# Three heads per exp in two buffers of three banks, one accumulator bank per span, slice sums turned round, later keys and queries lifted by DMA

## The edit

- The score tiles go through six banks, three to a buffer; one exp instruction takes three tiles (128 x 1536), across the borders of steps: 171 of them in place of 256. The probabilities have 18 tiles in place of 12.
- Both groups of a span accumulate in one bank. The weights of a value matmul are 25 columns wide, with the nine columns of the head in the first or the last rows and zeros in the others; one turn of 128 x 512 and one reading per span in place of two.
- One bank is left for all the work under the steps, each piece waiting for the reading of the one before.
- For spans 1 to 3, keys and queries are no longer spread by matmuls and read by VectorE: the three bf16 parts are written to a DRAM tensor and read back into place by DMA (3 out, 12 in per span), into tiles that GpSimd has filled with the constant rows. Span 0 is spread as before.
- The slice sums take the token rows as weights and the slice weights as moving data: one matmul of 512 columns for each token tile in place of four of 66. Those of span 2 move from the tail into the loop. In the tail the norm is summed by matmuls of its own, and the division is done on the turned sums; four transposes and two VectorE operations fall away.
- Part of the first norm of the last eight token tiles moves to GpSimd and into the loop.

```diff
-PROBS = 6
+PROBS = 18
 LAG = 2
 VW = DH + 1
+GROUP_ROW = 2 * DH
+VM = GROUP_ROW + VW
+VS = GROUP_ROW + 2 * VW
+UNIT = 3
+SCORE_BUFS = 2
+PV_BANK, UNDER = 6, 7
...
+UNITS = -(-ATT_STEPS * HG // UNIT)
+def unit_tiles(u):
+    return range(UNIT * u, min(UNIT * (u + 1), ATT_STEPS * HG))
+def units_through(n):
+    return (HG * n + HG - 1) // UNIT + 1
...
-        vals = sb("vals", [P, TILES, H, VW])
+        vals = sb("vals", [P, TILES, HG, VS])
...
+            def parts_out(c, part):
+                sp.dma_start(parts_dram[c, part].rearrange("i d x t -> x (i d) t"), parts[:, c, part, :]
+                             ).then_inc(outs[part], 16)
+            def keys_in(c, slot, run):
+                sp.wait_ge(outs[run - 1], 16 * c)
+                for i in range(2):
+                    at = HALF * i + DH * slot
+                    sp.dma_start(Ks[at:at + DH * run, c, :, :].rearrange("p a t -> p (a t)"),
+                                 parts_dram[c, 0:run, i, :, 4:8].rearrange("a d x t -> a d (x t)")
+                                 ).then_inc(S[f"k_in{c}"], 16)
+            def queries_in(c, part, slot, run):
+                for i in range(2):
+                    at = HALF * i + DH * slot
+                    sp.dma_start(Qs[at:at + DH * run, c, :, :].rearrange("p a t -> p (a t)"),
+                                 parts_dram[c, part, i, :, 0:4].rearrange("d x t -> d (x t)").unsqueeze(0)
+                                 .to_broadcast([run, DH, HEAD_PAIRS * SPAN])).then_inc(S[f"q_in{c}"], 16)
+            sp.wait_ge(S["k_set"], 1)
+            for c in range(1, SPANS):
+                sp.wait_ge(S["p0_ok"], c)
+                parts_out(c, 0)
+                sp.wait_ge(S["mid_ok"], c + 1)
+                parts_out(c, 1)
+                sp.wait_ge(S["parts_ok"], c + 1)
+                parts_out(c, 2)
+                keys_in(c, 5, 1)
+                keys_in(c, 3, 2)
+                keys_in(c, 0, 3)
+                sp.wait_ge(S["q_set"], 1)
+                for part, slot, run in ((0, 0, 3), (1, 3, 2), (2, 5, 1)):
+                    queries_in(c, part, slot, run)
...
+            nc.gpsimd.tensor_copy(Ks[:, 1:SPANS, :, :].rearrange("p c a t -> p (c a t)"),
+                                  W["shift_one"].to_broadcast([P, (SPANS - 1) * HEAD_PAIRS * SPAN])
+                                  ).then_inc(S["k_set"], 1)
...
+            lo, m = 8, 8
+            pool.wait_ge(S["late_rs"], 1)
+            nc.gpsimd.tensor_tensor(h1[:, lo:, :], nat[:, lo:, P:P + V],
+                                    rs[:, 0, 0:m].unsqueeze(2).to_broadcast([P, m, V]), ALU.mult
+                                    ).then_inc(S["late_h"], 1)
...
+            nc.gpsimd.tensor_copy(Qs[:, 1:SPANS, :, :].rearrange("p c a t -> p (c a t)"),
...
-            def scores(n, pr):
+            def score_tile(m):
+                n, pr, i = m // HG, m // 2 % 2, m % 2
                 c, g, J = steps[n]
-                s = 2 * n + pr
-                pair = 2 * g + pr
-                if c == 0:
-                    pe.wait_ge(S["k_ok"], HEAD_PAIRS * (J // 4) + pair + 1)
-                if n == 0:
-                    pe.wait_ge(S["q_first"], 2)
-                elif n == first[2 * c + g]:
-                    pe.wait_ge(S["q_ok"], pr + 1 if c == 0 else 2 + HEAD_PAIRS * (c - 1) + pair + 1)
-                if s >= 2:
-                    pe.wait_ge(S["exp_done"], s - 1)
-                for i in range(2):
-                    rows = slice(HALF * i, HALF * i + HALF)
-                    t = mm(bank(2 * pr + i), Ks[rows, J // 4, pair, J % 4 * P:(J % 4 + 1) * P], Qs[rows, c, pair, :],
-                           start=True, stop=True)
+                pair = 2 * pr + g
+                if i == 0 or m % UNIT == 0:
+                    if c == 0 and J < 4:
+                        pe.wait_ge(S["k_ok"], 2 * g + pr + 1)
+                    elif c == 0 and J % 4 == 0:
+                        pe.wait_ge(S[f"k_in{J // 4}"], 16 * 6)
+                    if n == 0:
+                        pe.wait_ge(S["q_first"], 2)
+                    elif n == first[2 * c + g]:
+                        if c == 0:
+                            pe.wait_ge(S["q_ok"], pr + 1)
+                        else:
+                            pe.wait_ge(S[f"q_in{c}"], 16 * 6)
+                if m == 4:
+                    pe.wait_ge(S["k_ok"], HEAD_PAIRS)
+                rows = slice(HALF * i, HALF * i + HALF)
+                return mm(bank(m % 6), Ks[rows, J // 4, pair, J % 4 * P:(J % 4 + 1) * P], Qs[rows, c, pair, :],
+                          start=True, stop=True)
+            def scores(u):
+                if u >= SCORE_BUFS:
+                    pe.wait_ge(S["exp_done"], u - SCORE_BUFS + 1)
+                for m in unit_tiles(u):
+                    t = score_tile(m)
                 t.then_inc(S["scores"], 1)
...
             def values(n):
                 c, g, J = steps[n]
-                grp = 2 * c + g
                 if c == 0:
                     pe.wait_ge(S["v_ok"], J // 4 + 1)
-                if n == first[0]:
-                    pe.wait_ge(S["k_ok"], HEAD_PAIRS)
-                if n == first[grp] and grp >= 2:
-                    pe.wait_ge(S["att_norm"], grp - 1)
-                pe.wait_ge(S["exp_done"], 2 * n + 2)
+                if n == 0:
+                    pe.wait_ge(S["q_ok"], 2)
+                elif n == SPAN_STEPS * c:
+                    pe.wait_ge(S["osb_ok"], c)
+                pe.wait_ge(S["exp_done"], units_through(n))
                 if cornered(c, J):
                     pe.wait_ge(S["corner_done"], 2 * (g + 1))
                 for j in range(HG):
-                    s = (2 * n + j // 2) % PROBS
-                    t = mm(ps[32 * j:32 * j + VW, 6 + g, :], vals[:, J, HG * g + j, :], prob[:, s, j % 2, :],
-                           start=(n == first[grp]), stop=(n == last[grp]), skip_group_check=True)
+                    s = (HG * n + j) % PROBS
+                    t = mm(ps[32 * j:32 * j + VM, PV_BANK, :], vals[:, J, j, VW * g:VW * g + VM], prob[:, s, :],
+                           start=(n == SPAN_STEPS * c), stop=(n == SPAN_STEPS * c + SPAN_STEPS - 1),
+                           skip_group_check=True)
                 t.then_inc(S["pv_done"], 1)
...
-            def slice_sums(c, b, tiles=range(4)):
-                for s in tiles:
-                    if s == 0:
-                        pe.wait_ge(S["wT_ok"], 4 * c + 4 if c < SPANS - 1 else 4 * c)
-                    pe.wait_ge(S["w_ok"], 4 * c + s + 1)
-                    for a in range(4):
-                        t = mm(bank(b)[:, a * P:a * P + V + 2], wn[:, s, a * P:(a + 1) * P],
-                               xa[:, 4 * c + s, 0:V + 2], start=(s == 0 and a == 0), stop=(s == 3 and a == 3),
-                               skip_group_check=True)
+            def slice_sums(k):
+                s = k % 4
+                if s == 0:
+                    pe.wait_ge(S["wT_ok"], k + 4)
+                t = mm(bank(UNDER)[0:V + 2, :], xa[:, k, 0:V + 2], wn[:, s, :], start=(s == 0), stop=(s == 3))
...
             with pe.If(is_fast != 0):
+                u = 0
                 for n in range(ATT_STEPS + LAG):
-                    if n < ATT_STEPS:
-                        scores(n, 0)
+                    if u < UNITS:
+                        scores(u)
+                        u += 1
                     if n >= LAG:
                         values(n - LAG)
-                    if n < ATT_STEPS:
-                        scores(n, 1)
+                    while u < min(UNITS, units_through(n)):
+                        scores(u)
+                        u += 1
                     under(n)
-                turn(2 * SPANS - 1)
+                turn(SPANS - 1)
...
             c = SPANS - 1
-            slice_sums(c - 1, 5, [0])
-            att_turned(c, 0)
-            slice_sums(c - 1, 5, [1])
-            projection(c, 1)
-            slice_sums(c - 1, 5, [2, 3])
-            keep_clock(7, 10)
+            keep_clock(3, 4)
+            att_turned(c, 2)
+            projection(c, 3)
+            norms, sums = bank(1)[0:V + 2, :], bank(0)[0:V + 2, :]
+            pe.wait_ge(S["z_read"], c)
+            mm(norms, W["norm_pick"][0:V + 2, :], zsum[:, :], start=True, stop=False)
+            mm(sums, ident[0:V + 2, 0:V + 2], zsum[:, :], start=True, stop=False)
+            keep_clock(7, 8)
             x2_turned(c, 2)
             keep_clock(7, 4)
-            pe.wait_ge(S["z_read"], c)
             for s in range(4):
                 slice_logits(4 * c + s, 3 + s, 0)
             keep_clock(7, 16)
-            pe.wait_ge(S["slog_read"], TILES)
-            slice_sums(c, 3)
-            weights_turned(4 * c, 0, 0)
-            weights_turned(4 * c + 1, 1, 0)
-            pe.wait_ge(S["z_div"], 1)
-            for a in range(4):
-                t = tr(bank(4)[0:V + 2, a * P:(a + 1) * P], z[:, a, :], ident)
-            t.then_inc(S["z_T2"], 1)
```

(176 more changed lines are left out.)

410 lines of the change are left out of this document (203 added, 207 removed).

## The computation

```python
# attention, nh = 8, dh = 8, T = 2048
attn = jnp.einsum('bnhd,bmhd->bhnm', q * scale, k)
attn = jax.nn.softmax(attn + bias[None], axis=-1)
out = jnp.einsum('bhnm,bmhd->bnhd', attn, v)
...
# slices, H = 8, D = 64, G = 64
slice_weights = jax.nn.softmax((x_mid @ W_slice + b_slice) / temp, axis=-1)
slice_norm = slice_weights.sum(axis=2)
slice_token = jnp.einsum('bhnc,bhng->bhgc', fx_mid, slice_weights)
slice_token = slice_token / (slice_norm[..., None] + 1e-05)
q = slice_token @ W_q
...
```

## The kernel as it stood

| | before |
|---|---|
| median of 3 runs (range) | 423.38 us (423.14 to 425.75) |
| the profiled execution: time, span | 425.0 us, 423.2 us |
| TensorE busy, matmul | 379.3 us (90%), 2578 instructions |
| ScalarE busy | 289.8 us (68%) |
| VectorE busy | 176.5 us (42%) |
| GpSimd busy | 27.2 us (6%) |
| mean granted TensorE clock | 0.966 of full speed |
| first to last start of the attention's exps | 82.5 to 365.8 us |
| chain that ended last | TensorE 62%, ScalarE 15%, VectorE 11%, issue 10% |

### Profiler output for the unedited kernel

How to read it: one execution, slowest core, us unless ns; L and a number is a source line. 1 busy time by engine, 2 the same in 40 slices (tenths; PEclk the granted TensorE clock), 3 DMA queues, 4 the chain that set the end, 5 groups by cost and what they waited for, 6 DMA issues and landing times.

```text
span 423.2 us, 6620 instructions
## 1 busy us (share of the span) xinstructions
PE 379.3 (90%) x2578; PEld 163.5 (39%) x2578; DVE 176.5 (42%) x555; ACT 289.8 (68%) x362; POOL 27.2 (6%) x30
## 2 busy tenths in 40 slices
PE   6789898798988999999899999999999989779885
PEld 6566787512222112222124222222422222177862
DVE  4556648795255122253610153531132352125641
ACT  1135545475676999998996998999699999601411
POOL 1500012000000000000200000020000020000200
PEclk9999999979799999999999999999999999958999
DMA  8400000000000000000000000000000000000002
GB/s 272 101 2 0 2 1 2 0 0 2 2 0 0 2 2 2 0 2 0 2 1 2 2 0 2 0 2 1 2 2 0 2 0 2 2 4 0 2 2 50
DMA packets 3459, 4.94 MB, mean 12 GB/s; under 512 B 2272, under 2 KB 2528, under 8 KB 3424
## 3 DMA queue, kind: packets, MB, share of 16 engines
q1 hardware_dynamic: 3424, 4.47, 3.7%
HBM read 3.95 MB, written 0.52 MB: 11 GB/s over the span
## 4 chain that ended last, share of the span: by engine, by line
PE 62%; ACT 15%; DVE 11%; issue 10%; DMA 1%; POOL 0%; ACTq 0%; DVEq 0%
PE ps L595 19%; ACT prob L1387 13%; PE ps L576 13%; PE ps L657 4%; PE ps L359 4%; PE ps L638 3%; PE ps L529 3%; PE ps L433 2%; PE ps L818 2%; PE ps L622 1%; PE ps L603 1%; PE ps L516 1%; PE ps L646 1%; ACT wn L1377 1%; DVE wT L943 1%
## 5 line engine op out<-in xcount | busy, mean ns | idle before, releaser
L1387 ACT ACTIVATE prob<-ps 128x1024 f32<-128x1024 f32 x256 | 244.9, 1026 | 34.8 <-PE ps L576 34.1
L595 PE MATMUL ps<-prob,vals 128*9 128x512 f32 x1024 | 137.1, 608 | 0.1
L576 PE MATMUL ps<-Qs,Ks 64*128 64x512 bf16 x512 | 96.6, 393 | 15.6 <-ACT prob L1387 11.9
L576 PEld LDWEIGHTS ps<-Qs,Ks 64*128 64x128 bf16 x512 | 24.9, 93 | 160.5 <-ACT prob L1387 95.1
L343 POOL TENSOR_TENSOR wn<-wn,s 128x512 f32<-128x512 f32 x15 | 15.5, 1042 | 314.9 <-DVE s L1115 314.8
L359 PE MATMUL ps<-pack_early 128*128 128x128 f32 x222 | 31.4, 299 | 4.4 <-DMA pack_early<-in_early 4.2
L359 PEld LDWEIGHTS ps<-pack_early 128*128 128x128 f32 x222 | 30.1, 214 | 5.5 <-DMA pack_early<-in_early 4.2
L595 PEld LDWEIGHTS ps<-prob,vals 128*9 128x9 f32 x1024 | 15.2, 88 | 31.8 <-issue 28.9
L1377 ACT ACTIVATE wn<-wn 128x512 f32<-128x512 f32 x14 | 8.9, 635 | 23.0 <-DVE wn L1107 23.0
L1125 DVE COPY wT<-ps 128x512 f32<-128x512 f32 x12 | 8.3, 692 | 33.1 <-PE ps L646 33.1
L657 PE MATMUL ps<-xa,wn 128*128 128x66 f32 x128 | 18.9, 313 | 3.4 <-issue 3.1
(11 more groups left out here) (227 smaller groups left out, 333.7 us busy)
## 6 DMA issues: line engine op xcount, KB each, us to landing
pack_msg<-in_msg SPq DMA_DIRECT2D x1, 682.0 KB, 7.0
pack_ffn<-in_ffn SPq DMA_DIRECT2D x1, 612.0 KB, 7.1
pack_corner<-in_corner SPq DMA_DIRECT2D x1, 516.0 KB, 9.6
xT<-in_ids SPq DMA_DIRECT2D x2, 256.0 KB, 4.4
out<-prob SPq DMA_DIRECT2D x2, 256.0 KB, 3.0
pack_early<-in_early SPq DMA_DIRECT2D x1, 393.5 KB, 3.4
pack_mlp<-in_mlp SPq DMA_DIRECT2D x1, 384.0 KB, 5.9
folds<-in_fx SPq DMA_DIRECT2D x1, 256.0 KB, 9.5
```

The source lines that it names most:

```text
L576: t = mm(bank(2 * pr + i), Ks[rows, J // 4, pair, J % 4 * P:(J % 4 + 1) * P], Qs[rows, c, pair, :], start=True, stop=True)
L595: t = mm(ps[32 * j:32 * j + VW, 6 + g, :], vals[:, J, HG * g + j, :], prob[:, s, j % 2, :], start=(n == first[grp]), stop=(n == last[grp]) ...
L1387: a(prob[:, s % PROBS, :, :], ps[:, 2 * pr:2 * pr + 2, :], ACT.Exp).then_inc(S["exp_done"], 1)
```

## A guess before measuring

ScalarE's exps were taken to set the pace: 423.4 us less 14 for exps and 10 for idle time, tail and loop launch 0, gave 399.4; with 2 us for key waits, 401 us, between 392 and 412.

## On the chip

The edit cost 2.9% of the run time.

The changed kernel is slower. The ratio to the kernel before is 1.0287, with a 95% interval of 1.0232 to 1.0342; before took 423.38 us (median). Of the changed kernel's five executions (434.4, 437.4, 442.1, 444.2 and 450.3 us) the ratio uses the first two, whose mean granted clock was highest; the profiled one is the 434.4, with a span of 432.6 us against 423.2. I had predicted 401.

A forecast was written before the change was run, and what follows sets the result against it.

The forecast's parts named there:

- An exp of three tiles occupies 1.35 us against 0.957 for two, 14 us less in all: ScalarE's exps: 171 three-tile exps of about 1.35 us take 231 us, against 244.9 us for 256 exps; 14 less.
- Of ScalarE's 34 us of idle time a third comes back: ScalarE's idle time before exps: longer exps cover the values block and spreading matmuls leave TensorE, so 10 us come back.
- 2 us for waits at the keys of the second block: First span: 2 us added for waits at the second block's keys, taking the sum from 399.4 to 401 us.
- The tail: 0: After the loop: eight float32 matmuls of about 1.07 us each cost what the removed division and transposes give back; 0.
- The strongest way to the other side: half clock for a span, 450 us: TensorE's clock falls to half for a span: some 50 us more in 32 steps, about 450 us; slower by over 1% 0.07.

## Afterwards

### Why the prediction was wrong

The changed kernel took 434.4 and 437.4 us in its two fastest executions, 1.0287 times the 423.4 us before. I had predicted 401 us, with 2 us for waits at the later keys. The main cause of the loss is that wait: TensorE stands 13.1 us and then 2.6 us in the first span until keys come back from DRAM. A kernel without these waits (its first span reads the first 512 keys again in place of the later ones, and GpSimd's fill and some token work come later) took 422.4 us, 0.995 of the kernel before. The main cause of the missing gain is another: with three tiles to an exp TensorE, not ScalarE, sets the pace of spans 1 to 3. With two tiles to an exp in three buffers, all else as changed, those spans are 12.1 us shorter and the kernel took 422.5 us. With both edits it took 408.6 us, a ratio of 0.964. Neither cost alone makes the kernel slower than it was; together they do.

That 408.6 lies within my range of 392 to 412, and not by the terms of my sum: in that kernel the exps keep ScalarE busy for 242.8 us, 2 less than before and not 14, and its idle time is 14.8 us, 20 less and not 10.

Point by point:

- *An exp of three tiles occupies 1.35 us against 0.957 for two, 14 us less in all.* The first price was right, the second was the step that failed. 0.957 us is the mean over all 256 exps, of which many stand alone and show their full length of 1.02 us. Exps that follow each other without a gap overlap, and then two tiles cost less. Timelines of the kernel before and then of the changed one, both with exps back to back:

```profile
362.04 3.77 ACT L1387 ACTIVATE prob<-ps 128x1024 f32<-128x1024 f32 x4 [0.27 <-PE ps L576]
```

```profile
145.18 10.85 ACT L1478 ACTIVATE prob<-ps 128x1536 f32<-128x1536 f32 x8
```

  From one start to the next that is (3.77 - 1.02) / 3 = 0.92 us for two tiles and (10.85 - 1.45) / 7 = 1.34 us for three. Over all exps that follow without a gap the trace gives a mean of 0.912 us (147 distances) and 1.339 us (55). By estimate 256 x 0.912 = 233.5 us stand against 171 x 1.339 = 229.0: 4 or 5 us to gain where ScalarE is never kept waiting, and the busy sum, 244.9 to 241.1 us, gave 3.8. The 1.42 us for three tiles, from which I expected no gain at all when I tried two, was a mean that took in two distances of 1.52 us, at which ScalarE had waited for TensorE.

- *Of ScalarE's 34 us of idle time a third comes back.* It grew by 13.5 us. The growth is the wait for keys: without it the idle time was 30.6 us, 4 less than before. The rest of the third was missed because I had left TensorE's score work per step unchanged. A score matmul works on one half of TensorE's rows, and two of them on the two halves take as long as one: 0.39 us for one or two, 0.60 and 0.61 for three or four. The Trainium skill ("TensorE: Matmul & The Clock Gate", Part 3: Packing small matmuls) says that matmuls on different row groups of the array run at the same time; these four durations agree. A group of three pays for four. The score matmuls' busy time rose from 96.6 to 104.4 us, and a group of three with the values behind it takes 1.52 us in the loop (from 202.07 to 203.59), with four groups in three steps. That takes back what the 72 removed spreading matmuls (9 us) had freed. 61 of the 170 distances between exps are 1.52 to 1.54 us, TensorE's cycle and not ScalarE's 1.34. ScalarE was busy for 62.4 us of a window of 70 in which TensorE was busy for 69.3; with two tiles to an exp in three buffers it was 67.4, and the score matmuls of spans 1 to 3 took 66.3 us in place of 75.6. A third buffer alone had little to give, as TensorE waited for an exp for 0.2 us in these spans.

- *2 us for waits at the keys of the second block.* The term that failed worst: 15.8 us, and about 3 us more by the lower clock in the work behind the waits. I had named the round trip by DRAM as a risk and not laid its steps end to end. From the third bf16 part to the first score it took 9.7 us, 4.2 of them for issuing six transfers. Ahead of it, VectorE's cast took 5.41 us in place of 0.43, held up by GpSimd's fill of 6144 columns (5.76 us); with the fill moved behind, the cast took 0.43 us again and the wait 8.0 in place of 13.1 us. The Trainium skill ("SBUF — State Buffer", Who interferes with whom) says that VectorE casts in certain modes and GpSimd lock a shared pair of ports for the whole of an instruction; the cast of 5.41 us beside the fill and of 0.43 us without it agrees. It also says that a VectorE instruction with two inputs in SBUF contends with a GpSimd one that reads there: the subtraction beside GpSimd's bias addition took 1.64 us, 0.69 elsewhere, which agrees too.

- *The tail: 0.* In the profiled executions it is even, 55.2 and 55.1 us, but by luck of the clock. Where the ten microseconds after the last span ran at half clock, as in the kernel before, the new tail took 59.5 us. Two reasons are in the trace. The division was done on 4 values per partition and is done on 512 now, and it waits 3.5 us after the last slice weights for TensorE to finish the sums, eight float32 matmuls of 512 columns (before, the last sum was taken up 1.3 us after the last weights). Timelines of before and then of after:

```profile
399.25 0.18 DVE L1263 RECIPROCAL prob<-prob 128x4 f32<-128x4 f32 x1
...
401.42 1.10 PE L785 MATMUL ps<-prob,pack_early 128*128 128x64 f32 x8 [0.41 <-DVE prob L1268]
```

```profile
405.15 3.35 DVE L1354 RECIPROCAL prob<-ps 66x512 f32<-66x512 f32 x1 [3.52 <-PE ps L842]
...
409.28 1.10 PE L857 MATMUL ps<-prob,pack_early 128*128 128x64 f32 x8 [2.00 <-DVE prob L1357]
```

  From the last slice weights (397.28 and 401.63 us) to the matmuls that take the quotient it was 4.1 us and is 7.7 us: what the removed transposes saved is more than used up. That part of the tail wasn't tried by itself.

- *The strongest way to the other side: half clock for a span, 450 us.* The clock did fall, but for a few microseconds. It was 0.50 for 3.5 us of work behind the long wait, 0.87 and 0.96 in the windows from 130 to 150 us, and 1.00 from 155 us to the end of the loop. With 11.5 us of filler matmuls in the long wait it stayed at 1.00, and the work from the wait to the end of span 0 took 55.1 us in place of 58.3: 3 us, where the way to 450 us had some 50. Some executions did take 442 to 450 us at a lower mean clock; they left no trace, and where they lost it is open.

- *Not separated:* how the 8 us that remain of the wait divide between issuing the transfers (three out, six in for the keys), their flight, and VectorE's order of work. Keys and queries spread by matmuls in the new kernel weren't tried.

### What to carry to other kernels

Before merging instructions to save a fixed cost, read the distance from start to start in a run without gaps, for both sizes, and leave out distances at which the engine waited for its feeder. If they are nearly proportional to the size, as 0.91 and 1.34 us were here, the fixed cost is mostly hidden and there is little to save. Then ask what grouping by three does to the engine that feeds them: work that runs in pairs pays for four. And lay a detour through DRAM end to end (last producer, issue of every transfer, flight, first consumer) against the time at which the consumer needs it, with what else the engines do in that stretch.

### What the runs showed that I had not expected

- A VectorE reciprocal of 66 x 512 float32 took 3.35 us, where a product of the same shape took 0.69.
- A GpSimd instruction that only fills a tile stretched a VectorE cast from 0.43 to 5.41 us.
- Two unrelated losses of almost the same size: taking away either brought 422.4 and 422.5 us, both 408.6.
- The changed kernel's times spread over 16 us (434.4 to 450.3); without the new waits of the first span they spread over 0.8 us in ten executions, though filling the long wait with matmuls left them 9 us apart.
- The profiled execution of the changed kernel was lucky in two places outside the loop. Its granted clock between 60 and 70 us was 1.00, where the six kernels made from it had 0.71 to 0.84 and started the loop 1.6 to 2.5 us later; and their tails took 1.3 to 4.5 us more. By estimate these two places alone put an execution of it at 437 to 441 us.
